# One elementwise product moved from VectorE to GpSimd, and a third weight buffer, in a fused attention and feed-forward kernel

### What is the reference?

```python
xn = _layernorm(x)                                    # (4, 4096, 2048) f32
qkv = einsum('nlck,cki->nlci', xc, Wqkv) + bqkv       # 32 chunks c of 64 channels k
scores = einsum('nlcd,nled->nldce', q, k) / 8         # per token and channel d: 32x32
ctx = einsum('nldcm,nlcd->nldm', softmax(scores), v)
s = einsum('nlck,ko->nlco', ctx.transpose(0, 1, 3, 2), Wout) + bout
gate = silu((xn @ w_gate) * s_gate)                   # 2048 -> 8192, int8 weights
fuse = gate * ((xn @ w_up) * s_up)
g = silu((fuse @ w_down) * s_down)                    # 8192 -> 2048
return x + s * g
```

### What does the change do?

The second product of a unit is issued by GpSimd and no longer by VectorE. The gate and up weights get a third buffer of their own, with a third semaphore, and a group of weight loads is issued two ahead of its use, no longer one.

```diff
-        wgubf_v = [abf[:, i * 4096:(i + 1) * 4096] for i in range(2)]
+        wgu3 = sb("wgu3", [128, 4096], BF16)
+        wgubf_v = [abf[:, 0:4096], abf[:, 4096:8192], wgu3[:, :]]
...
-        sl_wgubf = [Slot(), Slot()]
+        sl_wgubf = [Slot(), Slot(), Slot()]
...
-        dma_wgu = [P.new_sem(f"d_wgu{i}") for i in range(2)]
+        dma_wgu = [P.new_sem(f"d_wgu{i}") for i in range(3)]
...
         def ffnA_load(m, extra_dep):
-            slot = m % 2
+            slot = m % 3
...
         def ffnA_tt(m, tt, tc):
-            slot = m % 2
+            slot = m % 3
...
-                    tfu = P.op("vector", lambda e, g=gsl, f=fsl: e.tensor_tensor(
+                    tfu = P.op("gpsimd", lambda e, g=gsl, f=fsl: e.tensor_tensor(
                         fuse_st_v[f], fuse_st_v[f], uu_v[g], ALU.mult),
                         deps=[tgr, tu])
...
             if loads:
                 micro.append(loads[0])
+                if len(loads) > 1:
+                    micro.append(loads[1])
             for u in range(len(loads)):
-                if u + 1 < len(loads):
-                    micro.append(loads[u + 1])
+                if u + 2 < len(loads):
+                    micro.append(loads[u + 2])
                 micro.extend(tts[u])
```

### Where does the old version spend its time?

The page is one execution under the profiler, slowest core; times in us unless marked ns, Lnnn a source line. Parts: engine busy times, 40 slices in busy tenths (PEclk is TensorE's granted clock), DMA queues, the critical chain, the costliest instruction groups (busy, mean ns, idle before and its releaser), DMA issues.

```text
span 5741.6 us, 40674 instructions; the slowest of 8 cores (5723.0 to 5741.6 us)
## 1 busy us (share of the span) xinstructions
PE 3463.3 (60%) x13325; PEld 1352.5 (24%) x13584; DVE 4282.3 (75%) x7511; ACT 1742.7 (30%) x1537; POOL 204.3 (4%) x388
## 2 busy tenths in 40 slices
PE   3555646464555556455546464646555539898989
PEld 0011212121222222121212121212222114333433
DVE  1369999999999999999999999999999951111111
ACT  2223433333333433333333333333434310000000
POOL 0000000000000000000000000000000001111111
PEclk8777767676767777777777676777777769999999
DMA  3010100000000000000100000000000035656564
GB/s 96 30 39 22 35 22 27 22 27 23 25 27 30 24 25 28 21 28 22 35 22 27 22 27 21 27 26 26 27 28 28 14 118 186 211 182 209 187 213 169
DMA packets 184514, 341.52 MB, mean 59 GB/s; under 512 B 47472, under 2 KB 121328, under 8 KB 176112
## 3 DMA queue, kind: packets, MB, share of 16 engines
q0 software_dynamic: 51200, 218.13, 10.5%
q1 hardware_dynamic: 99312, 112.39, 6.2%
q10 hardware_dynamic: 33792, 8.39, 0.7%
HBM read 179.47 MB, written 58.72 MB: 41 GB/s over the span
## 4 chain that ended last, share of the span: by engine, by line
DVE 72%; PE 18%; issue 4%; DMA 4%; ACT 1%; SPq 1%; DVEq 0%; POOL 0%; ACTq 0%; POOLq 0%
PE pb L676 15%; DVE ctx_s L536 11%; DVE E_s L524 10%; DVE E_s L455 10%; DVE zt L472 6%; DVE Zall L495 4%; DVE zt L475 4%; DVE zt L516 3%; DVE zt L513 3%; DVE abf L617 3%; DVE zt L477 3%; DVE zt L445 2%; DVE zt L442 2%; DVE zt L479 2%; DVE Zall L485 2%
## 5 line engine op out<-in xcount | busy, mean ns | idle before, releaser
L589 PE MATMUL pb<-xn,abf 128*128 128x512 bf16 x3919 | 1714.9, 438 | 1239.0 <-ACT abf L606 1230.5
L593 PE MATMUL pb<-xn,abf 128*128 128x512 bf16 x4096 | 1777.2, 434 | 127.8 <-DVE zt L513 47.6
L461 ACT ACTIVATE E_s<-E_s 128x4096 bf16<-128x4096 bf16 x256 | 926.0, 3617 | 2377.5 <-DVE E_s L455 2370.3
L676 PE MATMUL pb<-xn,abf 128*128 128x512 bf16 x4014 | 939.4, 385 | 124.0 <-DMA xn<-fuse_d 53.7
L589 PEld LDWEIGHTS pb<-xn,abf 128*128 128x128 bf16 x4096 | 445.5, 109 | 1952.0 <-ACT abf L606 1272.5
L695 DVE SCALAR_TENSOR_TENSOR abf<-abf 128x512 bf16<-128x512 bf16 x64 | 44.3, 692 | 924.1 <-ACT abf L690 924.1
L593 PEld LDWEIGHTS pb<-xn,abf 128*128 128x128 bf16 x4096 | 445.7, 109 | 792.2 <-issue 245.9
L536 DVE TENSOR_TENSOR ctx_s<-ctx_s,E_s 128x2048 bf16<-128x2048 bf16 x496 | 607.6, 1225 | 17.0
L524 DVE TENSOR_TENSOR E_s<-zt,E_s 128x4096 bf16<-128x4096 bf16 x256 | 586.9, 2293 | 8.8
L455 DVE TENSOR_TENSOR E_s<-zt,k_sb 128x4096 bf16<-128x4096 bf16 x256 | 586.7, 2292 | 8.8
L676 PEld LDWEIGHTS pb<-xn,abf 128*128 128x128 bf16 x4096 | 385.0, 99 | 678.2 <-issue 161.9
(11 more groups left out here) (55 smaller groups left out, 2100.6 us busy)
## 6 DMA issues: line engine op xcount, KB each, us to landing
abf<-wd_pk POOLq DMA_DIRECT2D x256, 512.0 KB, 3.7
abf<-wgu_pk POOLq DMA_DIRECT2D x64, 1024.0 KB, 4.5
fuse_d<-abf SPq DMA_DIRECT2D x256, 128.0 KB, 1.8
xn<-fuse_d SPq DMA_DIRECT2D x16, 2048.0 KB, 22.3
af<-x_fm SPq DMA_DIRECT2D x4, 4096.0 KB, 16.4
af<-x_fm SPq DMA_DIRECT2D x64, 256.0 KB, 3.5
y_fm<-af POOLq DMA_DIRECT2D x64, 256.0 KB, 2.5
s_d<-s_stage ACTq DMA_DIRECT2D x64, 128.0 KB, 2.0
```

Of the source, the lines that this page charges most:

```text
L461: tX = P.op("scalar", lambda e, ev=ev2: e.activation(ev, ev, AF.Exp), deps=[tE])
L589: mmg = P.op("tensor", lambda e, w=w_g, rv=rv, f=(chi == 0), l=(chi == CH - 1), b=gbank: e.matmul(pb[b][:, 0:TT], w, rv, start=f, stop=l), ...
L593: mmu = P.op("tensor", lambda e, w=w_u, rv=rv, f=(chi == 0), l=(chi == CH - 1), b=ubank: e.matmul(pb[b][:, 0:TT], w, rv, start=f, stop=l), ...
L676: mmt = P.op("tensor", lambda e, w=w, rv=rv, f=(m == 0), l=(m == M - 1), b=bank: e.matmul(pb[b][:, 0:TT], w, rv, start=f, stop=l), deps=de ...
```

### What were the times without the change?

| quantity | value |
|---|---|
| time, median of 2 runs | 5800.26 us (5764.02 to 5836.5) |
| the profiled execution's own time | 5743.2 us |
| its span (slowest of 8 cores, 5723.0 to 5741.6) | 5741.6 us |
| VectorE (DVE) busy | 4282.3 us (75%) |
| TensorE (PE) busy | 3463.3 us (60%) |
| ScalarE (ACT) busy | 1742.7 us (30%) |
| GpSimd (POOL) busy | 204.3 us (4%), all but four instructions DMA issues |
| chain that ended last | DVE 72%, PE 18%, issue 4%, DMA 4% |

### Faster or slower?

Run time went up by 2.5%.

The changed kernel takes 5909.35 us (median of 11 runs, 5899.11 to 6080.97) beside 5842.43 us (10 runs, 5741.42 to 5915.64): a ratio of 1.0253, 95% interval 1.0168 to 1.0339. The ratios here come from undisturbed runs alone, most of which lie near 5740 us before and 5901 us after; the medians also hold runs in which some cores had a lower clock. The profiled executions span 5741.6 and 5899.2 us, 157.6 us apart, and the rest of this text accounts for these 157.6 us. Every line after the new buffer's has moved down by one: L617 before is L618 after, and the moved product, L622 before, is L623.

A forecast was written before the change was run, and what follows sets the result against it. VectorE was taken to bound the mixed stage. Over 256 units, a 1.04 us hold-up against 0.53 us saved gave +131 us, so from 5800 us the prediction was 5930 us, range 5650 to 6070.

The forecast's parts named there:

- VectorE sets the pace and the product is worth 136 us there: Mixed stage: VectorE busy 3998.99 of 4300 us; taking 256 products off it saves 136 us if GpSimd works beside it free.
- GpSimd's product holds VectorE up: Mixed stage: each product holds VectorE's two-operand neighbours about 1.04 us against 0.53 us saved, net +131 us (+41 to +218).
- the third weight buffer gives nothing: Gate and up weight loads: no gain, since TensorE never waits for a load and GpSimd idles 4439.6 us ahead of them.
- GpSimd's latency does not matter: Moved product in the mixed stage: no cost from latency, as a result tile is reused two units, over 30 us, later.
- The way in which the time would have come out faster: Mixed stage: VectorE and GpSimd overlap without stall, all 136 us kept, 5664 us; chance 0.25 of faster by over 2%.

### Why was the prediction right in its number and only half right in its reasons?

**The outcome and its main cause.** The kernel became 2.5% slower (ratio 1.0253, 1.0168 to 1.0339) because the move of the product to GpSimd costs VectorE, the engine that sets the pace, more than it saves, in two ways. The product's place on VectorE was worth about 136 us, but beside it on GpSimd VectorE's other instructions grew by 193 us, a net loss of 57 us. And weight loads that stand behind the product in GpSimd's queue came late, which added 101 us of waiting to VectorE (105.9 us against 5.2 us). The sum, -136 + 193 + 101 = +158 us, meets the 157.6 us between the two profiled spans. It is an account of VectorE's own queue, and edits that took each cause away bear it out. With constant writes in place of the product, which read no SBUF, VectorE's busy time fell from 4366.5 to 4193.2 us; the kernel still took 1.0009 of the time before, since the loads stayed late. With the loads issued earlier and all other engines in the same order, the changed kernel took 5811.46 us beside some 5901 us, about 90 us less, and was still 1.2% slower than before: some 10 of the 101 us stayed lost, because products that had fallen into VectorE's waits now held it up too. With both edits at once it took 0.9802 of the time before.

**That VectorE sets the pace and the product is worth 136 us there: right.** With constant writes in place of the product and the loads issued earlier, the span was 109.9 us under the one before; another 17.1 us went into VectorE instructions that the constant writes still lengthened. Together that is 127 us of the 136.

**That GpSimd's product holds VectorE up: right, but sized too high.** The forecast took the product to last 1.04 us, estimated from VectorE's own time on this tile, and to hold VectorE for all of it. The product lasted longer, 1.14 to 1.54 us (1.27 in the mean), but the instructions that stayed on VectorE grew by only 193.0 us in all, 0.75 us a product. The timeline after the change shows where the difference goes. The VectorE instruction under way when the product starts is not touched (0.34 us as always); the next one ends just behind the product (1.12 instead of 0.35 us), so a product of 1.19 us cost 0.77 us; and 15 of the 256 products fell where VectorE was waiting and cost nothing. This term, 266 us in the forecast and 193 us measured, was 73 us too large.

The Trainium skill ("SBUF — State Buffer", "Who interferes with whom") says that a VectorE instruction with two SBUF inputs and a GpSimd instruction that reads SBUF exclude each other, the second blocked until the first has ended. The trace agrees: a product ended at 2006.06 and the VectorE instruction blocked behind it at 2006.20. The same section says that a GpSimd instruction that only writes does not contend with a two-operand VectorE instruction; this agrees as well, with 348 and 425 ns under the constant writes, as before the change.

**That the third weight buffer gives nothing: right by itself, wrong beside the moved product.** With buffer and load order alone the ratio was 1.0001 (0.9959 to 1.0043). With the product alone moved, on two buffers and in the old order, it was 1.0488 (1.0470 to 1.0506), and VectorE waited 203.5 us at the borders of the attention tiles, against 105.9 us in the whole change. Buffer and order thus win back about half of what the move of the product loses. Which of the two does it, the runs do not separate.

**That GpSimd's latency does not matter, since a result tile is reused over 30 us later: this step failed.** It looked at one resource, the result tile, and at the usual distance of two units. It missed that GpSimd also issues the weight loads and works in order. Before, a load went out as soon as TensorE had left its buffer (GpSimd's 4439.6 us of waits ahead of these loads were all on TensorE). After, the loads of an attention tile stand behind a product that waits for VectorE: at a border, the product at 1183.70, the loads at 1184.79, TensorE's next matmul at 1190.38 after 14.18 us without work, then ScalarE, whose exponential (1201.79) stands behind that unit in its own queue, then VectorE for 3.57 and 3.68 us. Over 15 borders TensorE waited 208.5 us for loads, and VectorE waited 101 us more than before. Nor is the distance always 30 us: at the borders units follow closely, and even before the change ScalarE waited 19 times, 32.6 us in all, for the store of an earlier result in the tile that it was to write. When an edit of the load order brought the units at the borders closer together, these waits came to 89.2 us, and the span was 5971.8 us although no gate or up load was late.

**The number came from two errors that nearly cancel.** Forecast: -136 + 266 = +131 us (rounded terms). Measured: -136 + 193 + 101 = +158 us. The hold-up was 73 us too large and the late loads, 101 us, were not in the sum; that the two are of like size is luck. The forecast of 5930 us also started from 5800 us, a median of two runs; from the profiled span before, 5741.6 us, the same sum gives 5873 us beside the measured 5899.2 us. The way in which the time would have come out faster, both engines at work without a stall, is refuted by the stretched instructions.

### What carries over to other kernels?

Before you move elementwise work from a saturated VectorE to GpSimd, ask two things: what VectorE does at that moment (here the next instruction stopped for most of the product), and what else stands in GpSimd's queue. An engine that only issues transfers is not idle in a harmless sense: its promptness is worth something, and a compute instruction that waits for another engine passes its wait on to every transfer behind it. When you test an order, compare the order of every engine first, since an entry moved in a schedule can shift the others.

### What did the runs show of the hardware that was not expected?

- GpSimd's product of two 128x512 bf16 tiles took 1.14 to 1.54 us (mean 1.27), against 0.425 us on VectorE; the one that started at 2061.93, 0.17 us into a two-operand VectorE instruction of 0.69 us, took 1.53 us, and the one at 2024.60, beside VectorE's one-operand additions to k, took 1.15 us.
- The product also held up VectorE instructions with a single tile operand: the addition to q at 1190.11 (L446) took 1.09 us instead of 0.25, and those to k (L422) went from 254 to 309 ns in the mean.
- GpSimd's constant write of a 128x512 bf16 tile took 0.53 us and left VectorE's two-operand instructions alone, but lengthened those with one tile operand, 251 to 260 ns for L446 and 254 to 292 ns for L422, averaged over all of them.
- A half-microsecond weight load issue behind a late product cost far more than the product's own time: 13.9 us of TensorE in the mean at each of 15 borders, and 16.2 us with the product moved alone.
